# A graph network's edge softmax: node-number work moved into the edge scoring, weight folds re-ordered, key copies on one engine, a layer's low parts ahead of its expert sums

## The edit

The node-number work leaves the softmax for the scoring. ScalarE makes `srep` there, in float16, after quad 1's one-hots; TensorE multiplies it with `turner`, the float16 identity beside the differences of its neighbouring columns, so one product of 256 columns gives both the transposed numbers and their differences (11 products after quads 0 to 2, 16 small ones after quad 3, all in the psV banks). ScalarE copies and squares them (`nodes_out`, in quads 2 to 4), scales `Fs` (quad 5) and makes `M` (quads 37 to 40). The value projection starts at tile 17. `Wg` is made in 11 instructions and transposed group by group behind `fold(0)`; folds 1 and 2 stand ahead of the selection's small products, folds 3 and KC right behind them. In the convolution, `wll` moves behind the first `x_low`, both engines do `y_low`/`y_high` and `x_low` ahead of the expert sums, and the root moves behind `y_high`. All 40 key copies are ScalarE's.

```diff
 # edge_scores
-        V_FROM, V_EVERY = 12, 3
+        V_FROM, V_EVERY = 17, 3
+            def nodes_out(n):                                   # ScalarE
+                act.wait_ge(s.nodes, n + 1)
...
+                by_e = src[:, 0:(g1 - g0) * 2 * P].rearrange("p (g e) -> p g e", e=2 * P)
+                nc.scalar.activation(Ft[:, g0:g1, :], by_e[:, :, 0:P], ACT.Copy)
+                nc.scalar.activation(by_tile(Fs)[:, g0:g1, 1:P], by_e[:, :, P + 1:2 * P], ACT.Square).then_inc(s.nodes_sb, 1)
...
+                if v == 1:
+                    nc.scalar.activation(srep[:, :, :, :], recs[:, 0:ST, 3]...., ACT.Copy).then_inc(s.srep, 1)
+                elif v == 2:
+                    nodes_out(0)
+                    nodes_out(1)
...
+                elif v == 37:
+                    act.wait_ge(s.vs, NT + 1)
+                    distant(0, 0, 6)
...
+            def nodes_in(n):                                    # TensorE
+                if n == 0:
+                    pe.wait_ge(s.srep, 1)
+                    pe.wait_ge(s.turner, 1)
+                if n >= 2:
+                    pe.wait_ge(s.nodes_sb, n - 1)
...
+                for g in range(g0, g1):
+                    last = nc.tensor.matmul(dst[:, (g - g0) * 2 * P:(g - g0 + 1) * 2 * P], srep[:, g, :, :].rearrange("p h t -> p (h t)"),
+                                            turner[:, :], start=True, stop=True)
...
+                            pe.wait_ge(s.nodes_sb, 7)
...
+                for n in ((0, 1), (2, 3), (4, 5), (6,))[v] if v < 4 else ():
+                    nodes_in(n)
 # edge_softmax, TensorE
             fold(0)
+            for n in range(3):
+                pe.wait_ge(s.wg, n + 1)
+                for g in range(*third(n)):
+                    last = nc.tensor.transpose(...Wg[:, g, :, :]...)
+                last.then_inc(s.tps, 1)
             fold(1)
+            fold(2)
             pe.wait_ge(s.sel, 1)
...
+            fold(3)
+            pe.wait_ge(s.row1, 1)
+            fold(KC)
             for n in range(3):
                 pe.wait_ge(s.tb, n + 1)
...
-            fold(3)
-            pe.wait_ge(s.row1, 1)
-            fold(KC)
 # sage, ScalarE
             for t in range(3):
                 norm.root(act, t)
-                if t == 1:
+                norm.apply(act, xn[:, t, :], R0[:, t, :], t).then_inc(s.xn, 1)
+                if t == 0:
                     rows_in(0)
-                norm.apply(act, xn[:, t, :], R0[:, t, :], t).then_inc(s.xn, 1)
...
-                if t + 3 < NT:
-                    norm.root(act, t + 3)
                 if t >= 1:
                     y_high(t - 1)
                 if t + 3 < NT:
+                    norm.root(act, t + 3)
                     norm.apply(act, xn[:, t + 3, :], R0[:, t + 3, :], t + 3).then_inc(s.xn, 1)
 # sage, DVE
-                if t == 1:
+                if t == 0:
                     x_low(0)
+                    for c in range(KC):
+                        dve.wait_ge(s.whi, c + 1)
+                        v.tensor_tensor(wll[:, c, :], wl[:, c, :], wlh[:, c, :], ALU.subtract).then_inc(s.wll, 1)
             for t in range(NT + 1):
+                if t >= 1:
+                    y_low_and_z(0, t - 1)
                 if t + 1 < NT:
                     x_low(t + 1)
                 if t + 3 < NT:
                     expert_sums(t + 3)
                     norm.stats(dve, link, R0[:, t + 3, :], t + 3)
-                if t >= 1:
-                    y_low_and_z(0, t - 1)
-                if t + 3 < NT:
                     norm.scales(dve, link, t + 3)
 # random-feature attention, DVE
-                    if by_dve(last):
-                        dve.wait_ge(s.km, last + 1)
-                        v.tensor_copy(dash[NT * r + t][:valid(t), 2:4, :], twin[last % 3][:valid(t)]).then_inc(s.km_dve, 1)
-                    dve.wait_ge(s.km_act, copied(last + 1)[0])
-                    dve.wait_ge(s.km_dve, copied(last + 1)[1])
+                    dve.wait_ge(s.km_act, 4 * t + 2 * r + 2)
```

More of the change, by code:

```diff
@@ L956, in edge_scores @@
         QUADS = -(-TILES // 4)
[L957 removed]
+        sb, ps, s = b.tools(ctx, "identb ids idsT dist away ohT qe prod red wv_in vs vs_free v_sb turner srep nodes nodes_sb gone squared")
         arrived = [b.semaphore(f"k_in{i}") for i in range(KB)]
@@ L1110, in edge_softmax @@
     with ExitStack() as ctx:
-        sb, ps, s = b.tools(ctx, "c srep_s tpw tps evac ends sel selc carried squared minus back spread tb fin less fw fw_free row1")
-        srep, Wg = sb("srep", [P, G, H, 16]), sb("Wg", [P, G, H, 16])
+        sb, ps, s = b.tools(ctx, "c wg tpw tps evac sel selc back spread tb fin less fw fw_free row1")
+        Wg = sb("Wg", [P, G, H, 16])
         Wt = sb("Wt", [P, G * P])
-        Ft = sb("Ft", [P, G, P])
-        Fs = sb("Fs", [P, G * P + 4])
         B = sb("B", [P, G, P])
         T = sb("T", [P, G, P])
-        M = [b.over("AT", f"M{q}", [P, G, P], F32, q * G * P) for q in range(2)]
-        X = sb("X", [P, 4, G])
-        Y = sb("Y", [H, 4, ST])
+        Fs, Yf, M = b.Fs, b.Yf, b.M
+        X = sb("X", [P, 2, G])
+        Y = sb("Y", [H, 2, ST])
         nf = sb("nf", [H, ST])
@@ L1233, in fold @@
                 fw.done(product(nc, dst[:, :], lhs, chunks(b.w2)))
-            pe.wait_ge(s.ends, 1)
-            pe.wait_ge(s.evac, 2)
-            ends_of(1, bank[1])
             pe.wait_ge(b.w12_in, 32)
             fold(0)
+            for n in range(3):
+                pe.wait_ge(s.wg, n + 1)
+                for g in range(*third(n)):
+                    last = nc.tensor.transpose(bank[3 + n][:, (g - 4 * n) * P:(g - 4 * n + 1) * P],
+                                               Wg[:, g, :, :].rearrange("p h t -> p (h t)"), ident)
+                last.then_inc(s.tps, 1)
             fold(1)
+            fold(2)
             pe.wait_ge(s.sel, 1)
-            ends_of(0, bank[0])
-            fold(2)
+            for t in range(16):
+                last = nc.tensor.matmul(bank[0][:H, t * 2 * G:(t + 1) * 2 * G], ident[:, t:t + 113:16],
+                                        X[:, :, :].rearrange("p q g -> p (q g)"), start=True, stop=True)
+            last.then_inc(s.selc, 1)
+            fold(3)
+            pe.wait_ge(s.row1, 1)
+            fold(KC)
             for n in range(3):
@@ L2238, in _ @@
             link(v.reciprocal(rdeg[:, :], rdeg[:, :]))
-            for c in range(KC):
-                dve.wait_ge(s.whi, c + 1)
-                v.tensor_tensor(wll[:, c, :], wl[:, c, :], wlh[:, c, :], ALU.subtract).then_inc(s.wll, 1)
             dve.wait_ge(s.b_hi, 1)
@@ L2446, in performer @@
         dash = [b.over(at, f"dash{n}", [P, 4, M], F32, i * BLK) for n, (at, i) in enumerate(homes)]
-        by_dve = lambda n: n % 8 == 7
-        copied = lambda n: (len([i for i in range(n) if not by_dve(i)]), len([i for i in range(n) if by_dve(i)]))
         mean = sb("mean", [P, KC])
```

148 lines of the change are left out of this document (91 added, 57 removed).

## What the kernel has to compute

```python
# layer 0: attention over edges, softmax over all edges of one origin node
scores = jnp.einsum('ehd,ehd->eh', q[origin], k[destination]) * SCALE
ws = scores * edge_weights
seg_max = jax.ops.segment_max(ws, origin, num_segments=N)
e = jnp.exp(ws - seg_max[origin])
denom = jax.ops.segment_sum(e, origin, num_segments=N)
values = jax.ops.segment_sum((e / denom[origin])[:, :, None] * v[destination], origin)
values = (values.reshape(N, D) @ W1 + b1) @ W2 + b2
# layer 1: mean over neighbours, and attention by random features
h = agg @ Wl.T + bl + x @ Wr.T
stab = jnp.max(data_dash)              # over all keys, heads and features
kp = ratio * (jnp.exp(data_dash - diag - stab) + EPS)
```

## Where the time went without the edit

| | |
|---|---|
| median of 3 runs | 1678.9 us (1676.84 to 1680.13) |
| the profiled execution | 1674.59 us, span 1672.8 us |
| PE / DVE busy | 1507.4 us (90%) / 1128.3 us (67%) |
| ACT / POOL busy | 544.1 us (33%) / 759.5 us (45%) |
| mean granted TensorE clock | 0.95 of full |
| DMA | mean 104 GB/s |

### Its profile

One profiled execution on the slowest core, in us unless ns is written; L12 is line 12 of the kernel. 1 busy time (PEld: TensorE's weight loads), 2 busy tenths in 40 slices (PEclk: granted clock), 3 DMA queues, 4 the chain that ended last, 5 costly groups with the idle time before them and its releaser, 6 DMA issues. The chain is left out here.

```text
span 1672.8 us, 21159 instructions
## 1 busy us (share of the span) xinstructions
PE 1507.4 (90%) x6335; PEld 958.9 (57%) x6335; DVE 1128.3 (67%) x2565; ACT 544.1 (33%) x1033; POOL 759.5 (45%) x741
## 2 busy tenths in 40 slices
PE   5699999799997899999895996889999979999887
PEld 5444588243333344444574664678887755855576
DVE  8788672599998799999656224655638064077664
ACT  3600344222224222211222333322314258356540
POOL 1577577677775477777332222303506301024420
PEclk8699999899998899999997998899999998999998
DMA  6211202677784377667504542411020001000002
GB/s 125 96 62 62 66 5 70 215 224 226 218 249 132 115 212 212 206 202 209 175 32 157 177 126 90 113 57 57 14 89 26 11 1 34 18 1 1 1 1 93
DMA packets 102784, 174.76 MB, mean 104 GB/s; under 512 B 39673, under 2 KB 49782, under 8 KB 102549
## 3 DMA queue, kind: packets, MB, share of 16 engines
q0 software_dynamic: 35440, 100.37, 21.1%
q1 hardware_dynamic: 67237, 73.00, 13.2%
HBM read 141.93 MB, written 31.38 MB: 104 GB/s over the span
## 5 line engine op out<-in xcount | busy, mean ns | idle before, releaser
L1290 POOL DMA_INDIRECT s_vbuf<-v_dram,s_recs_early x166 | 192.5, 1159 | 80.7 <-DVE s_vw L1391 63.2
L1000 POOL DMA_INDIRECT s_kbuf<-k_dram,s_recs_early x166 | 157.0, 946 | 62.9 <-issue 40.2
L1420 PE MATMUL s_acc<-s_vw,s_ohf 128*128 128x512 f32 x332 | 170.5, 595 | 0.0
L1087 PE MATMUL s_psQ<-s_q_rows,s_ohT 128*128 x332 | 163.8, 617 | 1.9 <-ACT s_ohT L1013 1.3
L1418 PE MATMUL s_acc<-s_ohd,s_ohf 128*128 128x512 bf16 (+1 forms) x498 | 120.5, 350 | 6.8 <-DVE s_ohf L1389 6.0
L409 POOL DMA_INDIRECT rec_dram<-s_rec,s_rowid x90 | 88.9, 988 | 77.3 <-DVE s_rowid L533 50.2
L1053 DVE TENSOR_TENSOR s_prod<-s_psQ,s_kbuf 128x512 f32<-128x512 f32 x166 | 113.0, 681 | 13.7 <-PE s_psQ L1087 12.2
L1418 PEld LDWEIGHTS s_acc<-s_ohd,s_ohf 128*128 128x128 bf16 x498 | 48.3, 97 | 122.7 <-issue 108.1
L1391 DVE TENSOR_TENSOR s_vw<-s_vbuf,s_W 128x512 f32<-128x512 f32 x166 | 113.3, 682 | 0.0
L1027 DVE TENSOR_REDUCE s_W<-s_prod 128x8 f32<-128x512 f32 x166 | 111.9, 674 | 0.0
L1087 PEld LDWEIGHTS s_psQ<-s_q_rows,s_ohT 128*128 128x128 f32 x332 | 59.6, 192 | 76.7 <-issue 76.7
(11 more groups left out here) (544 smaller groups left out, 3437.0 us busy)
## 6 DMA issues: line engine op xcount, KB each, us to landing
s_wall<-in_L_ffn_W SPq DMA_DIRECT2D x16, 512.0 KB, 8.7
y_slots<-s_y SPq DMA_DIRECT2D x27, 256.0 KB, 2.1
AT_dram<-s_A SPq DMA_DIRECT2D x10, 640.0 KB, 4.0
s_kbuf<-k_dram,s_recs_early POOLq DMA_INDIRECT x166, 3.8
s_vbuf<-v_dram,s_recs_early POOLq DMA_INDIRECT x166, 3.8
rec_dram<-s_rec,s_rowid POOLq DMA_INDIRECT x160
k_dram<-s_xn_rows SPq DMA_DIRECT2D x10, 256.0 KB, 2.0
q_dram<-s_xn_rows SPq DMA_DIRECT2D x10, 256.0 KB, 2.0
```

The lines of the kernel that those rows point to most:

```text
L1000: nc.gpsimd.indirect_dma_start(out=kbuf[t % KB][:, :], out_offset=None, in_=b.k_dram, in_offset=bass.IndirectOffsetOnAxis(ap=recs[:, t, 2: ...
L1087: nc.tensor.matmul(psQ[t % 4][:, :], lhs, q_rows[:, bass.ds(g, 1), :].rearrange("p t d -> p (t d)"), start=True, stop=True).then_inc(s.qe, 1)
L1290: b.nc.gpsimd.indirect_dma_start(out=b.vbuf[k][:, :], out_offset=None, in_=b.v_dram, in_offset=bass.IndirectOffsetOnAxis(ap=b.recs[:, t, 2 ...
L1420: nc.tensor.matmul(into(3, D), ohf[i][:, :], vw[i][:, :], start=False, stop=False, skip_group_check=True).then_inc(s.used, 1)
```

## Expected

TensorE and DVE were taken as full in the scoring, neither in the softmax, and a ScalarE-DVE chain as holding the convolution's rounds. Terms +1.6 - 7.1 - 0.8 + 0.3 - 4.0 + 0 = -10.0 gave 1668.9 us, range 1664.5 to 1674.5.

## On the chip

Change in run time: -0.51%.

| | device time, median | range |
|---|---|---|
| before | 1678.4 us | 1676.8 to 1680.1 |
| after | 1670.3 us | 1668.9 to 1670.7 |

The ratio is 0.9949 (95% interval 0.9936 to 0.9961): 8.15 us faster. Measured a second time, on another chip, the same two kernels gave 1679.9 and 1669.3 us, 0.9934 (0.9918 to 0.9950): 10.6 us. The prediction was 1668.9, 10.0 under before. The profiled executions differ by less: spans 1672.8 and 1667.0 us. Why, the experiments tell.

A forecast was written before the change was run, and what follows sets the result against it.

The forecast's parts named there:

- Key copies, -4.0: Key maxima: five DVE copies of 0.80 us go, ScalarE's copies stay under DVE's maxima; 4.0 us shorter.
- Softmax's end, -7.1: Softmax's end: folds 3 and KC move into TensorE's wait, so the stage ends with the exponentials, 7.1 us earlier.
- Softmax's start, -0.8: Softmax's start: transposes of Wg wait for a partly half-clock fold(0) of 5.1 us; scan taken as 0.8 us earlier.
- Scoring, +1.6: Scoring: TensorE's new work isn't covered; DVE is late by N - 1.1 at tile 144, 1.6 us, bounds 1.1 and 5.1.
- N: Scoring: TensorE's added work, 1.2 float16 products, 1.0 small products, 0.5 groups' waits: 2.7 us; 2.2 at least, 6.2 at float32's pace.
- Convolution, 0 (-1 to +2): Convolution's first part: loop 2.6 to 3.5 us late, rounds stay 8.46, 3.1 won at tile 8; net 0.
- The collision term: Convolution's start: second sums, 2.70 us while GpSimd's L2342 runs, take 1.60 later; 1.1 off, by the skill's SBUF lock rule.
- Rival B: Scoring pays more, float16 at float32's pace or ScalarE's nodes_out holding TensorE: +5.1, sum -6.5, 1672.4 us; chance 0.12.
- C: Softmax gaps too short for the folds at half clock: 3.0 us, fold(0) 1.4; sum -5.6, 1673.3 us; chance 0.08.
- D: The stage didn't wait for the fold's end, or the next stage swallows it: 7.1 missing, -2.9, 1676.0 us; chance 0.04.
- E: Convolution's loop falls to 1.2 GHz for good, rounds 12.2 us; with all of eight +20, 1699 us; chance 0.04.
- F: The scoring's cost vanishes and fold(0) is quick: -12.5, 1666.4 us; chance 0.04.

The follow-up runs named there:

- folds_behind: after with folds 3 and KC back behind the transposes back, their copies behind the exponentials: 1675.9 us, ratio 0.9986 to before.
- fold0_second: after with fold(0) behind the 11 transposes of Wg instead of ahead of them: 1668.8 us, ratio 0.9944 to before.
- conv_alone: before with only the new order of the convolution's first part: 1679.1 us, ratio 0.9993 to before.
- conv_old_front: after with the old convolution front (wll first, x_low(0) after the second tile), new loop order kept: 1665.2 and 1664.8 us, ratios 0.9909 and 0.9921 to before.
- nodes_more: after with each of the 11 float16 node products issued three times and each of the 16 small ones twice: 1673.2 us.
- edge_alone: before with only the scoring and softmax part of the change (the edge part): 1668.4 us, ratio 0.9927 to before.
- all_but_conv: after with the convolution's first part in its old order: 1667.4 us, ratio 0.9929 to before.
- after_again: after itself, unchanged, measured once more on another chip for a second trace: 1669.3 us, ratio 0.9934 to before.

## Review

### Why the prediction was right, point by point

The total was right (10.0 us; measured 8.15 and 10.6), and the two large terms carried it: of the signs that it named, the key copies' and the folds' came as described. Of the small ones several were off, in both directions.

- **Key copies, -4.0.** Right to 0.2 us in every kernel that has them. The maxima run back to back behind copies that come every 0.51 us, as the earlier trace rows had it. Timeline of after:

```profile
1344.31 5.17 ACT L2799 ACTIVATE s_dash<-s_banks 128x532 f32<-128x532 f32 x10
...
1345.03 4.76 DVE L2889 TENSOR_REDUCE s_kmax<-s_dash 128x4 f32<-128x1064 f32 x4 [1.64 <-ACT s_dash L2799]
```

- **Softmax's end, -7.1.** The mechanism is shown by folds_behind. Fold KC ends at 541.75 and the transposes back start at 541.71, at the last moment (0.3 us of room forecast, none left). In folds_behind, where no fold stands ahead of them, the transposes back start 24.13 us after the last scores, in after 24.16: they hardly waited for fold KC. The size was read from one trace in which fold 3 behind its waits took 4.64 us; in others it took 4.6 to 6.3. Against the mean of two traces the stretch from scan to next stage gained 8.3.
- **Softmax's start, -0.8.** Mis-sized: 0.1 to 0.3 at the scan, which starts 8.5 us after the stage's start and not 7.5 to 8. By the end of the last exponential 0.5 to 0.75 us are gained, 0.3 of it between the small scans over the tile ends and the carry (L1275), which no term had. `fold(0)` took 6.2 us start to start, not 5.1, because TensorE stayed at half clock through nearly all of it (window of after, granted clock 0.56), not for 3.4 us as in the two stretches of the earlier trace rows. It was inside the bound (6.9). Of an earlier scan the stage could have gained 0.6 us at most, as fold0_second shows: then TensorE's folds are the later ones.

```profile
518.70:524.90 6.20, 6.20 (x9) 2.57 (x10) 3.02 (x15) 0.00 (x0) 4.82 (x6) 0.56 0.42 114
```

- **Scoring, +1.6.** Measured 0.4 to 0.6. Two things. N was 2.4 us, not 2.7: the half microsecond for the six groups' waits didn't appear, so N - 1.1 is 1.3. And the stage begins at half clock, and how long varies: the first eight products took 6.10 us in the first trace of before, 5.42 in conv_alone, 5.33 and 5.50 in after, 5.99 in conv_old_front. Like with like, conv_alone and after differ by 1.0 us (219.3 and 220.3), before and conv_old_front as well (219.9 and 220.9). Three traces without the part have 219.8 to 220.0 us where those eight took 6.0 to 6.1, and seven with it 220.3 to 220.5 where they took 5.3 to 5.5. So the lag reaches DVE nearly as worked out, and the clock at the start hid half of it. nodes_more says the same: what TensorE gets more, DVE pays. The place was wrong: by the starts of DVE's instructions it falls behind in tiles 17 to 60, 0.6 us there, and not at tile 144.
- **Edge sums, +0.3.** Measured 0.6 between the means, with 0.7 of scatter between two traces of one kernel: in the bound (0 to 1.7), no more can be said.
- **Convolution, 0 (-1 to +2).** Measured +1.2. Of the mechanism the front held: the second sums start 17.5 us after the stage's start, 6.3 later than before, as forecast. The rounds were to stay at 8.46 us, and another length was a sign of being wrong: they took 8.53 in all kernels with the new loop, little, but not nothing. ScalarE's copies and TensorE's products there (timelines of after; the copy at 1050.78 is the second tile's, at 1054.04 before):

```profile
1050.78 0.58 ACT L2217 ACTIVATE s_xw<-s_bank 128x512 f32<-128x512 f32 x1
...
1108.88 0.58 ACT L2217 ACTIVATE s_xw<-s_bank 128x512 f32<-128x512 f32 x1
...
1111.30 1.16 PE L179 MATMUL s_bank<-s_wlh,s_xhi 128*128 128x512 f32 x4 [0.22 <-DVE s_y_lo L2328]
1112.72 1.19 PE L179 MATMUL s_bank<-s_wlh,s_xlo 128*128 128x512 f32 x4 [0.26 <-DVE s_xlo L2318]
```

  Tile 8's products start 2.42 us after the last full round's copy, where they started 5.84 after it, and wait 0.4 more for `x_low`: 3.0 won, 3.1 forecast. But half of it isn't the order's. The 5.84 was put down to `y_low` coming last in the round; 1.65 of it was the half clock in tile 7's products, for in edge_alone, old order at full clock, it is 4.19 (timeline; the round's copy is at 1105.62):

```profile
1109.82 1.17 PE L179 MATMUL s_bank<-s_wlh,s_xhi 128*128 128x512 f32 x4
```

  So the order itself wins 1.4 us there, and that the forecast met 3.0 was partly luck. The step that was mis-sized is the loop's start, 26.4 us after the stage's against 22.55: 3.8 late, where I had 2.6 to 3.5 and took the middle; and seven rounds took 58.1 instead of 57.7 us. Together 3.8 + 0.4 - 3.0 = 1.2. Beside the whole change the price is larger, 2.8 us (after against all_but_conv): with the edge part the old order escapes the half clock in tile 7's products, and the new order, where TensorE waits before them, has it (after, one window; in conv_alone it falls on tile 8's products instead):

```profile
1104.00:1108.00 4.00, 3.82 (x10) 3.03 (x11) 3.46 (x9) 0.20 (x1) 0.00 (x0) 0.57 0.00 0
```

  The collision term was right: the second sums took 1.60 us where they took 2.70, 1.1 less, as they no longer run beside GpSimd's subtraction (L2342, in the later kernels L2412: last at 1036.53 in after, over before they begin); in conv_old_front, where it runs at 1039.04, they take 2.70 again. With the rule that the prediction named (the Trainium skill, SBUF — State Buffer, section SBUF: two separate sides) the traces agree.
- **What no term had.** Start to scoring is 0.9 to 1.5 us shorter in after, with no edit in it; 298.0 to 298.1 us in all four kernels without the edge part, 296.3 to 298.1 in the ten with it. The clock from 60 to 80 us differs (0.59 in before, 0.66 in after), but after_again has 0.55 and gained as well. I can't say what does it; it stays open, and it makes the sum look better than its terms.
- **The anchor.** To take the difference off the median and not off the profiled execution was right for the reason now shown: that execution had escaped a half-clock piece of 3.3 us in the contexts which the other thirteen traces have.

Rival B (float16 at float32's pace) falls with 0.11 us a product. C (the folds' gaps too short) was close: no room was left, but nothing was late. D falls with folds_behind, E with rounds of 8.5 us, and F by the size of the softmax's start. Against the means of two traces the sum held because errors of the terms (-1.1 scoring, +0.6 softmax's start, -1.2 softmax's end, +1.2 convolution, +0.3 edge sums, -1.2 ahead of the scoring, and +1.8 in the stretches that no term names, mostly the contexts, which were fast in the first trace of before) nearly cancel. The forecast of the total is shown right; as a sum of terms it was partly lucky.

### What to carry to other kernels

Side work that must be done anyway belongs in the waits of a chain, not behind it. Whether it fits is an addition of durations, and once the waits are filled two chains can end together, as here, so that moving the start of one earlier brings nothing (fold0_second). An edit that moves work out of an engine's idle front into a place ahead of someone's next step is not free because the sum of work is the same: here the late `wll` and early `x_low(0)` cost 3.3 us of a stretch, and putting them back gave a faster kernel. Before small terms are read from a profile, take a second profile of the same kernel: here two executions of one program differed by 8.3 us of span, in stretches that nobody had edited.

### What the runs showed of the hardware

TensorE's half clock is a term of its own size in this kernel: the same eight instructions of a fold took 3.60, 3.70, 4.64, 5.66, 6.28 or 6.36 us, by what TensorE had done before them and by the execution. It recurs at the same places (softmax's first fold, the seventh tile's products, the contexts) and one upstream edit can switch a place on or off for all executions seen (the old order's 203.4 and 201.8 us, three traces and two), which I had not expected. I also hadn't expected that eleven small DVE instructions of 128 x 128 elements take 2.98 us, 0.27 each, nearly what one of 1408 took (2.58 us); I had put them at 3.9.
